# Three reciprocal square roots moved from GpSimd to VectorE in an attention and expert kernel

## The chip, the cores and the metric

The kernel runs on one core of a Trainium2 chip. Five engines work from five queues of their own, each strictly in its order: TensorE (PE, with weight loads as PEld), VectorE (DVE), ScalarE (ACT), GpSimd (POOL) and SyncE (SP), which issues DMAs. They meet by semaphores. The metric is the device time of one execution in microseconds, the median of three runs.

## What is computed

The input is x, 16 images of 128 channels by 32 x 32 places, float32. Each image goes through linear attention and then, place by place, through the two best of eight expert networks:

```python
x = x + conv_ref(_ln_c(x), W_qkv, W_out, b_out, g_norm, g_out)
t = to_tokens(x)
t = t + ffn_ref(_ln_t(t), gate_w, gate_b, W1, b1, W2, b2)
x = from_tokens(t, x)
# conv_ref: RMS norm, QKV product, softmax of q over head dims, of k over places,
#           context, output product, RMS norm
# ffn_ref:  softmax of the gate, the two best experts of each token,
#           sum of weight * (gelu(t @ W1 + b1) @ W2 + b2)
```

Three of these norms need one over a square root for each token: the joint layer and RMS norm ahead of QKV, the RMS norm behind the output product, and the layer norm ahead of the experts.

## The kernel before

An image is 1024 tokens, eight tiles of 128. Its work is written against slots: a list per engine (`PE_SLOT`, `ACT_SLOT`, `DVE_SLOT`, `POOL_SLOT`) gives each step a slot within the image, images follow every 42 slots (`PERIOD`, less for the first four by `PACE`), and each engine's program runs over all slots in order and emits what is due. So the slots set only the order on each engine; time comes from the waits. An image's steps reach over some 110 slots, so two or three images are in work at a time.

The attention steps of image n that matter here are these. VectorE takes statistics of the transposed input (`bn1`, `stats1`, L804 to L812). GpSimd makes r1, the first root (L460 to L463, slot 9). ScalarE scales the QKV products by r1 (L531 to L540), VectorE uses it in `inverse` (L693). After the output product ScalarE sums squares (L557 to L563); GpSimd adds an epsilon and makes r_rms (L464 to L469, slot 51); VectorE scales the output with it (`norm0` to `norm2`, L745 to L760), adds x, takes statistics again (`bn2`, `stats2`, L814 to L823); GpSimd makes r2 (L470 to L473, slot 64); VectorE uses it in the gate's logits and in the normalised rows. VectorE then picks two experts for each token and finds each row's place (`find_rows`).

GpSimd sends the rows: 16 indirect DMAs of 128 rows per image from slot 91 on (`send`, L484), which wait for the places of that image. Slot 91 of image n is slot 49 of image n+1 and slot 7 of image n+2, so the sends stand in GpSimd's queue among the roots of the next two images. Images form groups of two. For a group there are 23 blocks of 256 rows, 184 in all; SyncE loads the block's rows and its expert's weights, TensorE turns it, multiplies up and down, ScalarE does gelu, VectorE takes the result out of PSUM with the bias (`take_y`, L928 to L934), SyncE stores it. The down product of a block waits for the take-out of the block before it. Some two periods later GpSimd fetches an image's rows back with 16 indirect DMAs (`fetch`, L498), ScalarE weighs them, VectorE adds them, TensorE turns them, and SyncE stores the output. A fetch waits for its group's stores and, by its ring of buffers, for the additions of two images earlier. Fetches begin with image 0's, at slot 28 of image 6.

The order on GpSimd at one slot is that of this loop:

```python
for g in ticks():
    for n in range(BATCH):
        power(n, g)
        for i in range(2 * TILES):
            if g == at(n, POOL_SLOT["send"]) + SEND_STEP * i:
                send(n, i)
            if g == FETCH_SLOT[n][i]:
                fetch(n, i)
```

Of the kernel before, what the change touches and what calls it, by code (L numbers as in the profile page):

```python
# [58 lines left out]
            "q_shift": 28, "k_max": 29.5, "k_shift": 31.5, "q_sum": 36, "q_norm": 37.75, "ctx": 40.25, "mix": 44.5,  # L59
            "norm0": 54, "norm1": 55, "norm2": 56, "x1": 58, "bn2_0": 59.5, "bn2_1": 60.75, "stats2": 62,  # L60
            "logits": 66.75, "scores": 72.25, "xf0": 78, "xf1": 79.25, "pick": 83, "place": 87.5, "table": 89}
POOL_SLOT = {"r1": 9, "rms": 51, "r2": 64, "send": 91}
# [8 lines left out]

def at(n, slot):

    return START[n] + round(4 * PACE[n] * slot) / 4

# [55 lines left out]

def uses_before(q, r):

    return (q - r + RING - 1) // RING


def build(nc, x, w_qkv, w_out, b_out, g_norm, g_out, gate_w, gate_b, w1, b1, w2, b2, out):
# [7 lines left out]
    with ExitStack() as ctx:  # L145
# [18 lines left out]
        minus_half = sb("minus_half", [P, TILES])  # L164
        rms_eps = sb("rms_eps", [P, TILES])
# [33 lines left out]
        st1 = sb("st1", [P, 5, TILES])  # L199
        r1 = sb("r1", [P, TILES])  # L200
# [17 lines left out]
        ss = sb("ss", [P, 2, TILES])  # L218
        r_rms = sb("r_rms", [P, TILES])
# [3 lines left out]
        r2 = sb("r2", [P, TILES])  # L223
        xf_tok = sb("xf_tok", [P, XF_RING, TILES, CH])
# [41 lines left out]
        s_st1, s_r1 = sem("stats1_step"), sem("r1_done")  # L266
# [13 lines left out]
        s_rms, s_y, s_x1 = sem("rms_step"), sem("normed_out"), sem("x1_done")  # L280
        s_st2, s_r2, s_xf = sem("stats2_step"), sem("r2_done"), sem("xf_done")
# [17 lines left out]
        ST1, ST2, GATE, PLACE, PLAN = 5, 7, 15, 5, 17  # L299
        WREADY = 6  # L300
        POOL_CONSTS = 6 + EXPERTS
# [133 lines left out]
        def _(pool):  # L435
            pool.memset(ident[:, :], 0.0).then_inc(s_ident, 1)
            pool.memset(ones[:, :], 1.0).then_inc(s_const, 1)
            pool.memset(minus_half[:, :], -0.5).then_inc(s_const, 1)
            pool.memset(rms_eps[:, :], RMS_EPS).then_inc(s_const, 1)
# [65 lines left out]
            for g in ticks():  # L505
                for n in range(BATCH):
                    power(n, g)
# [7 lines left out]
        def _(act):  # L515
# [8 lines left out]
            def attention(n, g):  # L524
# [6 lines left out]
                for t in [t for t in range(TILES) if g == at(n, ACT_SLOT["qkv"] + 1.1 * t)]:  # L531
                    if t == 0:
                        act.wait_ge(s_r1, n + 1)
                        act.wait_ge(s_const, POOL_CONSTS)
                        wait(act, s_gate_x, n)
                        wait(act, s_c_mm, n)
                        wait(act, s_q_tr, n * 2)
                    act.wait_ge(s_qkv_mm, n * TILES + t + 1)
                    act.activation(qkv[:, t, 0:QKV], ab[:, BANK_OF[f"Q{t}"], 0:QKV], ACT.Copy,  # L539
                                   scale=r1[:, t:t + 1]).then_inc(s_qkv, 1)  # L540
# [16 lines left out]
                for h in [h for h in range(3) if g == at(n, ACT_SLOT[f"square{h}"])]:  # L557
                    if h == 0:
                        wait(act, s_rms, n * 2)
                    act.wait_ge(s_fin, n * 3 + h + 1)  # L560
                    for k, t in enumerate(F_TILES[h]):
                        act.activation(square[:, t, :], ab[:, BANK_OF[f"F{h}"], k * WIDE:k * WIDE + P], ACT.Square,  # L562
                                       accum_out=ss[:, 0, t:t + 1]).then_inc(s_ss, 1)  # L563
# [58 lines left out]
        def _(dve):  # L622
# [58 lines left out]
            def attention(n, g):  # L681
                for h in [h for h in range(2) if g == at(n, DVE_SLOT[f"bn1_{h}"])]:
                    dve.wait_ge(s_x_tok, n * 2 + h + 1)
                    if h == 0:
                        wait(dve, s_r1, n)
# [4 lines left out]
                if g == at(n, DVE_SLOT["stats1"]):  # L690
                    dve.wait_ge(s_st1, n * ST1 + 1)
# [434 lines left out]
```

## Time and profile before

| what | value |
|---|---|
| median of three runs | 1205.47 us (1203.48 to 1206.67) |
| profiled execution, its own time | 1207.57 us |
| span of that execution | 1205.8 us |
| TensorE, weight loads | 718.5 us (60%), 590.7 us (49%) |
| VectorE, ScalarE | 536.8 us (45%), 514.0 us (43%) |
| GpSimd | 591.6 us (49%) |
| DMA | 173.44 MB, mean 144 GB/s |

The profile is one execution. Busy time is the time in which an engine works on an instruction; idle time in front of an instruction is put down to what released it, where a semaphore tells. "Remote" and "another core or an unknown queue" mean that the profile found nobody who released it at that moment; there is no other core here. Ends of matmuls are modelled and not recorded. PEclk is the clock granted to TensorE as a share of full speed; its two levels are 1.2 and 2.4 GHz, so 0.50 is the lower one.

### The profile page before, as it was taken

What the parts mean: (1) busy time and instruction counts of PE and PEld (TensorE: products, weight loads), DVE (VectorE), ACT (ScalarE), POOL (GpSimd) and SP (SyncE); (2) the same over time, 40 slices, a digit from 0 to 9 for tenths busy, and PEclk for the clock granted to TensorE, in tenths of its full rate; (3) what the DMA queues carried; (4) which work ended last, traced back from release to release, by engine and by line L of the source; (5) the groups of instructions that cost most, each with busy time, mean ns of one, the idle gap of its engine ahead of it and who ended that gap; (6) DMA issues with size and microseconds to landing.
All of it is one profiled execution on the core that took longest, in us unless ns stands there. A gap on an engine that the chain in (4) does not pass through costs nothing.

```text
span 1205.8 us, 15263 instructions
## 1 busy us (share of the span) xinstructions
PE 718.5 (60%) x3979; PEld 590.7 (49%) x3979; DVE 536.8 (45%) x1839; ACT 514.0 (43%) x1382; POOL 591.6 (49%) x602
## 2 busy tenths in 40 slices
PE   4555387875838567683856638674664735371931
PEld 2444366663727455462745537463643634361820
DVE  4668555743726255451834336461644513020211
ACT  2333265643627254451735425462643523150642
POOL 1146744365472715656263744647165555436055
PEclk9777799996978768895987868697787967585965
DMA  7102446754644536553663546544463645372722
GB/s 178 57 18 81 138 140 179 218 155 137 201 125 129 161 116 187 153 166 93 181 192 109 165 126 192 146 140 135 138 191 101 190 129 174 110 237 71 238 92 66
DMA packets 120862, 173.44 MB, mean 144 GB/s; under 512 B 20792, under 2 KB 82888, under 8 KB 120776
## 3 DMA queue, kind: packets, MB, share of 16 engines
q1 hardware_dynamic: 103352, 138.65, 38.7%
q0 software_dynamic: 16384, 33.59, 9.8%
q8 instruction: 34, 0.56, 0.2%
q14 instruction: 52, 0.43, 0.1%
q10 hardware_dynamic: 1040, 0.21, 0.1%
HBM read 112.86 MB, written 62.14 MB: 145 GB/s over the span
## 4 chain that ended last, share of the span: by engine, by line
another core or an unknown queue 28%; PE 23%; DVE 14%; issue 13%; ACT 10%; POOL 7%; DMA 2%; SPq 1%; POOLq 0%; ACTq 0%; DVEq 0%
PE y_ps L1058 6%; PE h_ps L1048 6%; PE ab L981 3%; POOL y_rows L498 2%; PE ab L968 2%; PE ab L993 2%; ACT hid L594 2%; ACT y_rows L581 2%; POOL rows_in L484 2%; PE t_ps L1039 2%; POOL r L463 2%; DMA xb<-rows_in 1%; ACT square L562 1%; DVE yb L932 1%
## 5 line engine op out<-in xcount | busy, mean ns | idle before, releaser
L484 POOL DMA_INDIRECT rows_in<-xf_tok,row_of x256 | 256.7, 1003 | 357.6 <-issue 229.2
L1058 PE MATMUL y_ps<-wb,hid 128*128 128x128 f32 x1472 | 235.4, 311 | 265.6 <-DVE yb L932 178.6
L1058 PEld LDWEIGHTS y_ps<-wb,hid 128*128 128x128 f32 x1472 | 216.4, 221 | 303.1 <-issue 264.0
L498 POOL DMA_INDIRECT y_rows<-rows_out,row_back x256 | 249.1, 973 | 150.9 <-issue 77.1
L932 DVE TENSOR_TENSOR yb<-y_ps,wb 128x256 f32<-128x256 f32 x184 | 77.5, 421 | 426.0 <-remote 331.4
L1048 PE MATMUL h_ps<-xt,wb 128*128 128x256 f32 x736 | 219.8, 427 | 0.0
L594 ACT ACTIVATE hid<-h_ps,wb 128x256 f32<-128x256 f32 x368 | 159.9, 479 | 123.0 <-remote 55.8
L588 ACT ACTIVATE xt<-t_ps 128x256 f32<-128x256 f32 x184 | 71.4, 388 | 262.1 <-remote 191.5
L1048 PEld LDWEIGHTS h_ps<-xt,wb 128*128 128x128 f32 x736 | 149.1, 221 | 26.0 <-issue 6.0
L539 ACT ACTIVATE qkv<-ab,r 128x392 f32<-128x392 f32 x128 | 74.9, 590 | 188.6 <-remote 81.1
L981 PE MATMUL ab<-wqkv_t,x_sb 128*128 128x392 f32 x256 | 118.1, 581 | 23.8 <-DVE gate_f L756 18.1
L1039 PE MATMUL t_ps<-ident,xb 128*128 128x128 f32 x368 | 82.8, 312 | 42.6 <-issue 18.1
L581 ACT ACTIVATE y_rows<-y_rows,share 128x128 f32<-128x128 f32 x256 | 89.0, 407 | 23.9 <-DMA y_rows<-rows_out,row_back 23.4
L1039 PEld LDWEIGHTS t_ps<-ident,xb 128*128 128x128 f32 x368 | 52.1, 161 | 54.4 <-issue 42.7
L981 PEld LDWEIGHTS ab<-wqkv_t,x_sb 128*128 128x128 f32 x256 | 52.7, 225 | 47.7 <-DVE gate_f L756 21.1
L968 PE MATMUL ab<-ident,x_tok 128*128 128x128 f32 x128 | 23.1, 310 | 46.4 <-DVE x_tok L942 46.2
L993 PE MATMUL ab<-qkv 128*128 128x129 f32 x256 | 41.3, 328 | 9.3 <-ACT qkv L548 9.0
L993 PEld LDWEIGHTS ab<-qkv 128*128 128x128 f32 x256 | 38.8, 239 | 12.8 <-ACT qkv L548 11.8
L941 DVE TENSOR_TENSOR x_tok<-x_tok,y_rows 128x512 f32<-128x512 f32 x32 | 22.0, 688 | 48.7 <-ACT y_rows L581 48.6
L968 PEld LDWEIGHTS ab<-ident,x_tok 128*128 128x128 f32 x128 | 17.1, 160 | 52.1 <-DVE x_tok L942 50.4
L473 POOL TENSOR_TENSOR r<-st,minus_half 128x8 f32<-128x8 f32 x16 | 26.7, 1670 | 25.3 <-DVE st L823 25.1
L1015 PE MATMUL ab<-mix,q_ch 128*128 128x136 f32 x256 | 35.9, 281 | 2.6 <-DVE mix L742 1.9
(165 smaller groups left out, 925.7 us busy)
## 6 DMA issues: line engine op xcount, KB each, us to landing
wb<-experts SPq DMA_DIRECT2D x184, 321.0 KB
xb<-rows_in SPq DMA_DIRECT2D x184, 128.0 KB
rows_out<-yb SPq DMA_DIRECT2D x184, 128.0 KB
rows_in<-zeros SPq DMA_DIRECT2D x78, 128.0 KB, 2.2
x_sb<-in_x_dram SPq DMA_DIRECT2D x16, 512.0 KB
out_dram<-out_sb SPq DMA_DIRECT2D x32, 256.0 KB
rows_in<-xf_tok,row_of POOLq DMA_INDIRECT x256
y_rows<-rows_out,row_back POOLq DMA_INDIRECT x256
```

The lines of the kernel that those rows point to most:

```text
L484: pool.indirect_dma_start(out=rows_in[group_of(n) % 2], out_offset=bass.IndirectOffsetOnAxis(ap=row_of[:, n % X1_RING, k, t:t + 1], axis=0 ...
L498: pool.indirect_dma_start(out=y_rows[:, r, k, :], out_offset=None, in_=rows_out[p % OUT_BUFS][0:BLOCKS[p] * ROWS, :], in_offset=bass.Indir ...
L539: act.activation(qkv[:, t, 0:QKV], ab[:, BANK_OF[f"Q{t}"], 0:QKV], ACT.Copy, scale=r1[:, t:t + 1]).then_inc(s_qkv, 1)
L581: act.activation(y_rows[:, r, i, :], y_rows[:, r, i, :], ACT.Copy, scale=share[:, n % X1_RING, i, t:t + 1]).then_inc(s_scaled, 1)
L588: act.activation(xt[:, q % 2, :], t_ps[:, 0:ROWS], ACT.Copy).then_inc(s_xt, 1)
L594: act.activation(hid[:, q % 2, k, :], h_ps[:, q % 2, k * ROWS:(k + 1) * ROWS], ACT.Gelu, bias=wb[:, q % RING, B1_COL + k:B1_COL + k + 1]). ...
L932: dve.tensor_tensor(yb[:, q % RING, :, :], y_ps[:, 0:ROWS].rearrange("p (s c) -> p s c", c=CH), wb[:, q % RING, B2_COL:B2_COL + CH].unsque ...
L981: pe.matmul(claim(n, f"Q{t}")[:, 0:QKV], x_sb[:, n % 2, t * P:(t + 1) * P], wqkv_t[:, :], start=True, stop=True).then_inc(s_qkv_mm, 1)
L993: last = pe.matmul(bank[:, 0:P + 1], qkv[:, t, K_COL:V_COL], qkv[:, t, V_COL:QKV + 1], start=t == 0, stop=t == TILES - 1)
L1039: last = pe.transpose(t_ps[:, i * P:(i + 1) * P], xb[:, r, i, :], ident[:, :])
L1048: last = pe.matmul(h_ps[:, q % 2, k * ROWS:(k + 1) * ROWS], wb[:, r, k * P:(k + 1) * P], xt[:, q % 2, :], start=True, stop=True)
L1058: last = pe.matmul(y_ps[:, i * P:(i + 1) * P], hid[:, q % 2, k, i * P:(i + 1) * P], wb[:, r, HIDDEN + k * CH:HIDDEN + (k + 1) * CH], start ...
```

## The change

The three roots are worked out on VectorE instead, without the power operation. `guess` is five operations: the number's bits are shifted right and taken from a constant, and one step of Newton's kind follows. `improve` is five more. All but two of the ten are followed by a wait of VectorE on its own semaphore.

The root of image n's square sums and the root of image n+1's first statistics are worked out together, on 16 columns (`root_guess` and `root_end`, due at slots 50.5 and 50.75 of image n). The guess waits for the squares and for the statistics, and an add of the epsilon stands ahead of it. The first image's first root is alone (`root_first`), the last image's square sums too. The third root is at slots 62.25 and 62.75, behind `stats2`. The users of the roots wait for other semaphores and read other tiles; the order of the rest stays. `power` and its two constants are gone, so that GpSimd has only sends and fetches after its constants.

```diff
-POOL_SLOT = {"r1": 9, "rms": 51, "r2": 64, "send": 91}
+POOL_SLOT = {"send": 91}
+HALF_EXP = 1595932665.0
+NEWTON = (0.703952253 * 2.38924456, 0.703952253)
+def root_slot(n, part):
+    if n < 0:
+        return at(0, DVE_SLOT["root_first"])
+    own = at(n, DVE_SLOT[f"root_{part}"])
+    return own if n == BATCH - 1 else max(own, at(n + 1, DVE_SLOT["stats1"]) + 0.25)
...
-            def power(n, g):
-                if g == at(n, POOL_SLOT["r1"]):
-                    wait(pool, s_qkv, n * TILES)
-                    pool.wait_ge(s_st1, n * ST1 + ST1)
-                    pool.tensor_tensor(r1[:, :], st1[:, 4, :], minus_half[:, :], ALU.pow).then_inc(s_r1, 1)
-                if g == at(n, POOL_SLOT["rms"]):
-                    wait(pool, s_y, n * 3)
-                    pool.wait_ge(s_ss, (n + 1) * TILES)
-                    pool.tensor_tensor(ss[:, 1, :], ss[:, 0, :], rms_eps[:, :], ALU.add).then_inc(s_rms, 1)
-                    pool.wait_ge(s_rms, n * 2 + 1)
-                    pool.tensor_tensor(r_rms[:, :], ss[:, 1, :], minus_half[:, :], ALU.pow).then_inc(s_rms, 1)
-                if g == at(n, POOL_SLOT["r2"]):
-                    wait(pool, s_xf, n * 2)
-                    pool.wait_ge(s_st2, n * ST2 + ST2)
-                    pool.tensor_tensor(r2[:, :], st2[:, 3, :], minus_half[:, :], ALU.pow).then_inc(s_r2, 1)
...
-                        act.wait_ge(s_r1, n + 1)
+                        act.wait_ge(s_root, roots(n))
...
+                if n == 0 and g == root_slot(-1, "a"):
+                    root_first()
+                if g == root_slot(n, "a"):
+                    root_guess(n)
+                if g == root_slot(n, "b"):
+                    root_end(n)
...
-                        dve.wait_ge(s_rms, n * 2 + 2)
+                        dve.wait_ge(s_root, roots(n + 1))
...
+                if g == at(n, DVE_SLOT["root2_a"]):
+                    wait(dve, s_xf, n * 2)
+                    dve.wait_ge(s_st2, (n + 1) * ST2)
+                    guess(st2[:, 3, :], root2_y[:, :], root2_t[:, 0, :], s_r2, n * ROOT)
+                if g == at(n, DVE_SLOT["root2_b"]):
+                    dve.wait_ge(s_r2, n * ROOT + 5)
+                    improve(st2[:, 3, :], root2_y[:, :], root2_t[:, 0, :], root2_t[:, 1, :], r2[:, :], s_r2, n * ROOT)
...
+            def guess(v, y, t, step, base):
+                then(dve.tensor_scalar(t.bitcast(I32), v.bitcast(I32), 1, None, ALU.logical_shift_right), step, base + 1)
+                then(dve.tensor_scalar(y.bitcast(I32), t.bitcast(I32), -1.0, HALF_EXP, ALU.mult, ALU.add), step, base + 2)
+                then(dve.tensor_tensor(t, y, y, ALU.mult), step, base + 3)
+                then(dve.scalar_tensor_tensor(out=t, in0=t, scalar=-NEWTON[1], in1=v, op0=ALU.mult, op1=ALU.mult),
+                     step, base + 4)
+                dve.scalar_tensor_tensor(out=y, in0=t, scalar=NEWTON[0], in1=y, op0=ALU.add, op1=ALU.mult).then_inc(step, 1)
+            def improve(v, y, t, u, out, step, base):
+                then(dve.tensor_tensor(t, y, y, ALU.mult), step, base + 6)
+                then(dve.tensor_tensor(t, t, v, ALU.mult), step, base + 7)
+                then(dve.tensor_scalar(u, t, 0.375, -1.25, ALU.mult, ALU.add), step, base + 8)
+                then(dve.tensor_tensor(u, u, t, ALU.mult), step, base + 9)
+                dve.scalar_tensor_tensor(out=out, in0=u, scalar=1.875, in1=y, op0=ALU.add, op1=ALU.mult).then_inc(step, 1)
+            def root_guess(n):
+                k = root_rows(n)
+                if n < BATCH - 1:
+                    dve.wait_ge(s_st1, (n + 2) * ST1)
+                dve.wait_ge(s_ss, (n + 1) * TILES)
+                then(dve.tensor_scalar(spread[:, 1, :], ss[:, :], RMS_EPS, None, ALU.add), s_root, roots(n) + 1)
+                guess(spread[:, k, :], root_y[:, k, :], root_t[:, 0, k, :], s_root, roots(n) + 1)
+            def root_end(n):
+                k = root_rows(n)
+                dve.wait_ge(s_qkv, (n + 1) * TILES)
+                wait(dve, s_inverse, n + 1)
+                wait(dve, s_y, n * 3)
+                dve.wait_ge(s_root, roots(n) + 6)
+                improve(spread[:, k, :], root_y[:, k, :], root_t[:, 0, k, :], root_t[:, 1, k, :], root[:, k, :], s_root,
+                        roots(n) + 1)
```

## Rows read from the trace of the kernel before

**Rows 1.** Page, parts 1 and 4: busy time; the chain that ended last.
```profile
PE 718.5 (60%) x3979; PEld 590.7 (49%) x3979; DVE 536.8 (45%) x1839; ACT 514.0 (43%) x1382; POOL 591.6 (49%) x602
...
another core or an unknown queue 28%; PE 23%; DVE 14%; issue 13%; ACT 10%; POOL 7%; DMA 2%; SPq 1%; POOLq 0%; ACTq 0%; DVEq 0%
```

**Rows 2.** Waits: who for whom, us in total, times, longest.
```profile
DVE yb L932 <- remote: 331.4, 41, 30.5
```

**Rows 3.** Order of time on GpSimd, image 8's cycle: start, us, instruction [idle before].
```profile
521.16 1.00 POOL L484 DMA_INDIRECT rows_in<-xf_tok,row_of  x1 [13.64 <-issue]
...
524.86 0.20 POOL L467 TENSOR_TENSOR ss<-ss,rms_eps 128x8 f32<-128x8 f32 x1 [1.37 <-ACT square L562]
...
526.79 1.63 POOL L463 TENSOR_TENSOR r<-st,minus_half 128x8 f32<-128x8 f32 x1
...
542.33 1.67 POOL L473 TENSOR_TENSOR r<-st,minus_half 128x8 f32<-128x8 f32 x1
...
566.87 0.95 POOL L498 DMA_INDIRECT y_rows<-rows_out,row_back  x1 [0.30 <-issue]
```

**Rows 4.** Order of time: one block's down product, and its take-out.
```profile
553.66 2.04 PE L1058 MATMUL y_ps<-wb,hid 128*128 128x128 f32 x8 [3.13 <-issue]
...
571.42 0.42 DVE L932 TENSOR_TENSOR yb<-y_ps,wb 128x256 f32<-128x256 f32 x1 [10.01 <-remote]
```

**Rows 5.** L932 by stretch: length, busy (blocks), PEclk, DMA share, GB/s.
```profile
521.20:532.40 11.20, 1.26 (x3) 1.00 0.55 158
532.40:545.00 12.60, 0.42 (x1) 0.92 0.66 197
545.00:549.00 4.00, 0.42 (x1) 0.50 0.47 121
549.00:571.40 22.40, 0.42 (x1) 0.58 0.31 87
571.40:591.90 20.50, 2.53 (x6) 0.86 0.56 162
```

**Rows 6.** Chain in order of time: one root, six images apart.
```profile
386.24 1.68 POOL r_rms L469
...
805.08 1.68 POOL r_rms L469
```

**Rows 7.** Groups by line on GpSimd: busy us, mean ns | idle before.
```profile
L463 POOL TENSOR_TENSOR r<-st,minus_half 128x8 f32<-128x8 f32 x16 | 26.8, 1677 | 17.4 <-DVE st L812 17.3
L469 POOL TENSOR_TENSOR r_rms<-ss,minus_half 128x8 f32<-128x8 f32 x16 | 26.8, 1675 | 1.3
L473 POOL TENSOR_TENSOR r<-st,minus_half 128x8 f32<-128x8 f32 x16 | 26.7, 1670 | 25.3 <-DVE st L823 25.1
```

**Rows 8.** Order of time on VectorE: three small operations of the second statistics.
```profile
617.65 0.17 DVE L818 TENSOR_TENSOR st<-bn 128x8 f32<-128x8 f32 x1
617.86 0.17 DVE L819 TENSOR_SCALAR st<-st 128x8 f32<-128x8 f32 x1
617.94 0.17 DVE L820 TENSOR_SCALAR st<-st 128x8 f32<-128x8 f32 x1
```

**Rows 9.** Waits for the roots.
```profile
ACT qkv L539 <- POOL r L463: 27.6, 4, 11.9
...
DVE inverse L695 <- POOL r L463: 22.7, 13, 5.4
...
DVE gate_f L781 <- POOL r L473: 11.1, 3, 4.2
```

**Rows 10.** Order of time on GpSimd, image 15's cycle: first send, last fetch.
```profile
1002.13 1.00 POOL L484 DMA_INDIRECT rows_in<-xf_tok,row_of  x1 [15.19 <-issue]
...
1041.55 0.95 POOL L498 DMA_INDIRECT y_rows<-rows_out,row_back  x1 [0.31 <-issue]
```

**Rows 11.** L932 by stretch, as in the fifth group, in two unbroken streams.
```profile
1002.10:1009.10 7.00, 0.84 (x2) 0.86 0.77 242
1009.10:1047.40 38.30, 0.42 (x1) 0.59 0.42 122
...
1074.40:1112.80 38.40, 0.42 (x1) 0.56 0.41 115
```

More of the change, by code:

```diff
@@ L129, in wait, with roots @@
         eng.wait_ge(sem, value)
+def roots(n):
+    return 0 if n < 0 else 10 + 11 * n
 def uses_before(q, r):
@@ L198, in build @@
         bn1 = sb("bn1", [P, TILES, 6])
-        st1 = sb("st1", [P, 5, TILES])
-        r1 = sb("r1", [P, TILES])
+        st1 = sb("st1", [P, 4, TILES])
+        spread = sb("spread", [P, 2, TILES])
+        root = sb("root", [P, 2, TILES])
+        root_y = sb("root_y", [P, 2, TILES])
+        root_t = sb("root_t", [P, 2, 2, TILES])
         inverse = sb("inverse", [P, TILES])
@@ L223, in build @@
         r2 = sb("r2", [P, TILES])
+        root2_y = sb("root2_y", [P, TILES])
+        root2_t = sb("root2_t", [P, 2, TILES])
         xf_tok = sb("xf_tok", [P, XF_RING, TILES, CH])
@@ L539, in attention @@
                     act.activation(qkv[:, t, 0:QKV], ab[:, BANK_OF[f"Q{t}"], 0:QKV], ACT.Copy,
-                                   scale=r1[:, t:t + 1]).then_inc(s_qkv, 1)
+                                   scale=root[:, 0, t:t + 1]).then_inc(s_qkv, 1)
                 if g == at(n, ACT_SLOT["exp_q"]):
@@ L558, in attention @@
                     if h == 0:
-                        wait(act, s_rms, n * 2)
+                        act.wait_ge(s_root, roots(n))
                     act.wait_ge(s_fin, n * 3 + h + 1)
@@ L684, in attention @@
                     if h == 0:
-                        wait(dve, s_r1, n)
+                        wait(dve, s_root, roots(n - 1))
                     for t in range(h * HT, (h + 1) * HT):
@@ L691, in attention @@
                     dve.wait_ge(s_st1, n * ST1 + 1)
+                    wait(dve, s_inverse, n)
                     stats1(n * ST1)
+                if n == 0 and g == root_slot(-1, "a"):
[4 more added lines that the diff above has]
+                    root_end(n)
                 if g == at(n, DVE_SLOT["inverse"]):
-                    dve.wait_ge(s_r1, n + 1)
-                    dve.tensor_tensor(inverse[:, :], st1[:, 4, :], r1[:, :], ALU.mult).then_inc(s_inverse, 1)
+                    dve.wait_ge(s_root, roots(n))
+                    dve.tensor_tensor(inverse[:, :], spread[:, 0, :], root[:, 0, :], ALU.mult).then_inc(s_inverse, 1)
                 if g == at(n, DVE_SLOT["gx"]):
@@ L754, in attention @@
                             out=x1_tok[:, n % X1_RING, t, :], in0=bank[:, k * WIDE:k * WIDE + P],
-                            scalar=r_rms[:, t:t + 1], in1=g_out_bc[:, :], op0=ALU.mult, op1=ALU.mult)
+                            scalar=root[:, 1, t:t + 1], in1=g_out_bc[:, :], op0=ALU.mult, op1=ALU.mult)
                     dve.tensor_tensor(
@@ L758, in attention @@
                         bank[:, 0:count * WIDE].rearrange("p (t c) -> p t c", c=WIDE)[:, :, P:WIDE],
-                        r_rms[:, tiles[0]:tiles[0] + count].unsqueeze(2).broadcast_to((P, count, EXPERTS)),
+                        root[:, 1, tiles[0]:tiles[0] + count].unsqueeze(2).broadcast_to((P, count, EXPERTS)),
                         ALU.mult).then_inc(s_y, 1)
@@ L767, in attention @@
                         dve.wait_ge(s_x1, n + 1)
-                        wait(dve, s_r2, n)
+                        wait(dve, s_r2, n * ROOT)
                     for t in range(h * HT, (h + 1) * HT):
@@ new lines, in root_rows, with root_first @@
+            def root_rows(n):
+                return slice(1, 2) if n == BATCH - 1 else slice(0, 2)
+            def root_first():
+                dve.wait_ge(s_st1, ST1)
+                k = slice(0, 1)
+                guess(spread[:, k, :], root_y[:, k, :], root_t[:, 0, k, :], s_root, 0)
+                dve.wait_ge(s_root, 5)
+                improve(spread[:, k, :], root_y[:, k, :], root_t[:, 0, k, :], root_t[:, 1, k, :], root[:, k, :], s_root, 0)
+            def root_guess(n):
[5 more added lines that the diff above has]
+                guess(spread[:, k, :], root_y[:, k, :], root_t[:, 0, k, :], s_root, roots(n) + 1)
```

30 lines of the change are left out of this document (12 added, 18 removed).

## The prediction

> **What bounds the kernel now.** I read the page first. No engine is full: TensorE is busy 60% of the span, ScalarE 43%, VectorE 45%, GpSimd 49%, and the largest part of the chain that ended last is time that no engine of this core owns, 28% [rows 1]. So the time lies in waiting, and the next views ask where. The table of waits puts 331.4 us in 41 waits on one line: VectorE's take-out of an expert block (L932) waits for something that the profile cannot name [rows 2].
>
> GpSimd's order of time shows what runs then. Image 8's cycle (images count from 0) begins with its first send at 521.16. After two sends GpSimd waits for the squares (524.86), works out two roots until 528.42, sends 11 more, stops at 542.33 for the third root, sends the last 3 and goes straight on to 16 fetches; the last ends at 567.82 [rows 3]. The eight matmuls of one block start at 553.66 and take 2.04 us by the profile, so end at 555.70. The take-out that waits for nothing but them and an old store starts at 571.42 [rows 4], 3.6 us after GpSimd's last fetch. The table by stretch says the same in blocks: 3 blocks in the first 11.2 us, 1 in 12.6 us of sends, 1 in the 4.0 us after the pause for the third root, 1 in 22.4 us of fetches, then 6 in 20.5 us while GpSimd is idle, the first of which only lets go what was held [rows 5]. My reading: while GpSimd issues indirect DMAs without a pause, TensorE's results reach the other engines late, and a pause of some 2 us lets them through. What a cycle takes is then the held time plus the free time that the rest of its 11.5 blocks (184 over 16 images) and its attention need.
>
> A cycle lasts 69.8 us: (805.08 - 386.24) / 6, six images apart in the chain [rows 6].
>
> **What the change takes away.** On GpSimd, per image: three powers of 1.68, 1.68 and 1.67 us [rows 7] and one small add of 0.20 [rows 3], 5.2 us, 83.5 us over 16 images; 591.6 busy [rows 1] becomes about 508. With them go their waits, which stand in GpSimd's queue ahead of sends: for the squares, the first statistics and the second statistics. The sends themselves wait only for rows of an earlier stage, the fetches for rows long stored and for ring places two images old. So I expect 16 sends and 16 fetches in one piece.
>
> **What it adds to VectorE.** Per image 11 operations for the joint root (one add, five for the guess, five for the improvement) and 10 for the other, on 8 or 16 elements. The second statistics are the like: a step that waits for the one before costs 0.21 us (617.65 to 617.86), one that doesn't 0.08 [rows 8]. Nearly all the new ones wait: 11 x 0.205 = 2.3 us and 10 x 0.205 = 2.1 us per image, 4.4 us, some 70 us over 16 images if nothing hid any of it; busy time rises by 346 x 0.17 = 59 us to about 596. The Trainium skill says, in VectorE: DVE Perf Modes, The DRAIN you can't avoid, that a semaphore after each of a chain of operations costs nothing extra. The 0.08 against 0.21 us disagrees for operations this small; by the page the chains would be 21 x 0.17 = 3.6 us per image.
>
> Where do the 2.3 us lie? The joint root stands before the next block's take-out, the adding of fetched rows and the norms, and TensorE's next down product waits for that take-out. But in its place VectorE no longer waits for GpSimd: from the squares to the second root took 524.86 to 528.42, 3.6 us [rows 3], against 2.3 now. So it is worth between -1.3 us (3.6 less 2.3, VectorE had nothing else to do) and +2.3 (it had); +1.0 is my value, as VectorE waited here 22.7 us in 13 images, 1.7 each [rows 9], and the early ones have the long waits. The other root stands behind the second statistics, where VectorE next waits for TensorE's QKV products: 0 to 2.1, taken as 0; if that cover goes, it is 2.1. One clock recovery per cycle goes the other way: the granted clock is 0.50 in the 4 us after the pause and 1.00 before [rows 5], so the 4.0 us at the lower of its two levels, 1.2 GHz, cost up to 2; I take -1.0. VectorE's edits together: 0, ends -2.3 to +4.4.
>
> New waits: the first half of the joint root waits for ScalarE's squares and sits in VectorE's queue ahead of a take-out, the add of fetched rows and the norms; TensorE's down product and QKV products (which need the norms' banks) are behind those. GpSimd waited at the same point, so its date does not move.
>
> **What an unbroken stream costs.** The trace has one. Image 15 has no later image's roots in its stream: first send 1002.13, last fetch 1041.55 plus 0.95, so 32 DMAs in 40.4 us [rows 10]. In it 2 blocks pass in 7.0 us, then 1 in 38.3 us; a later run of 32 fetches passes 1 in 38.4 us [rows 11]. These blocks had no attention beside them, so the numbers are if anything kind.
>
> The new cycle of an image with fetches: the stream is 40.4 us and lets go 3.6 us later [rows 3, 4], so 44.0. Of this some 6 us pass freely (estimate from the 7.0 us above) with 6 / 11.2 x 3 = 1.6 blocks; the other 38 us pass 1, and 1 more at letting go; I add half a block for sends, which hold less hard than fetches (1 in 12.6 us against 1 in 22.4). That is 4.1 of 11.5 blocks after 44.0 us. The remaining 7.4 pass at 20.5 / 5 = 4.1 us each (6 passed, but the first was held work): 30.3 us. Sum 74.3, against 69.8: +4.5. Ends: with 5.1 blocks by 44 us it is 70.2 (+0.4); with 3.1 it is 78.4 (+8.6). I take +3.6 rather than +4.5, since part of the work held in the stream needs only VectorE (norms, sums, the joint root) and is done there.
>
> This holds for the 11 cycles with fetches: 11 x 3.6 = 40 us. The images before them have sends only. There the waits for GpSimd's roots go: 27.6 + 22.7 + 11.1 = 61.4 us in all [rows 9], of which 4 ScalarE waits and 3 gate waits must be early, and VectorE gets 7 x 4.4 = 31 us of its own and longer unbroken sends. Between -30 (61.4 less 31) and +15 (half of 31 exposed): 0 taken. The tail, in which no image is left, is untouched. 1207.6 (the profiled execution) + 40 = 1247.6; that execution is 2.1 above the median of the runs, so 1245.5.
>
> **The rivals.**
> A: faster. GpSimd's stream itself is what the other engines follow, and its end is what frees them, whatever passed before. Then the stream that ended at 567.82 after 46.7 us ends after 40.4, 6.3 us earlier, and the cycle shrinks by it: 11 x (6.3 less 1.0 of VectorE) = 58 us, 1147. For it: VectorE and ScalarE wait 61.4 us for the roots. Against: most of those waits are early, and an unbroken stream passes 1 block in 38 us. The Trainium skill, SBUF — State Buffer, Who interferes with whom, speaks for this rival: DMA never contends with a compute engine, and TensorE never waits on anyone. The trace does not agree: matmuls due at 555.70 are not seen until 571.42, and in a stream blocks pass at a fifth to a third of the free rate [rows 4, 5].
> B: no change. A pause passes just the work of its own length, so that what is held moves and does not grow: 1205, give or take 4. The first pause (3.6 us, with nothing held just before it) is of that kind; the second, 1.8 us long, was followed by a whole block in 4.0 us, which is why I don't believe it for both. That GpSimd still pauses, since a fetch waits for its ring, comes here too.
> C: slower by VectorE. If the 4.4 us stand on the path in every image: 16 x 4.4 = 70, 1276. Against: VectorE is busy 45%, and idle in each stream. It decides if its busy share in the free stretch passes 95%.
>
> **How the numbers follow.** Forecast 0.60, A 0.20, B 0.14, C 0.06. The forecast's own range goes with +1.5 to +6 per cycle, 1222 to 1272. The range that should hold 8 in 10 takes in B and C and the upper edge of A: 1175 to 1282. A run of this kernel tells 0.3%, 3.6 us, from no change: faster 0.20, same 0.14, slower 0.66.
>
> **What would show it.** GpSimd: 32 DMAs in 40.4 us from the first send on, in every later image. The wait of L932's successor for the unnamed cause grows from 331 towards 400 us; granted clock 0.5 to 0.6 in the last 35 us of each stream with 1 or 2 blocks in it; cycles of 72 to 76 us. GpSimd busy 508, VectorE 596. I am wrong if 4 or more blocks pass between the 6th us of a stream and its end, if cycles shorten to 65 us, or if VectorE stands above 95% between streams.

## The result and the profile after

The changed kernel takes 1331.08 us (median of ten runs, 1328.56 to 1333.06) against 1206.55 for the kernel before (ten runs, 1202.59 to 1214.34): a ratio of 1.1025, interval 1.1002 to 1.1048, so 10.3% slower. The forecast was 1245.5 with a range of 1175 to 1282: the direction is right, the size is less than a third of what came, and the time lies outside the range. The profiled execution of the changed kernel took 1333.48 us with a span of 1331.7, 125.9 more than the span of before.

The page of the changed kernel, its busy times and its chain, answers to [rows 1]:

```profile
PE 705.6 (53%) x3979; PEld 577.6 (43%) x3979; DVE 593.6 (45%) x2185; ACT 515.3 (39%) x1382; POOL 499.0 (37%) x536
...
another core or an unknown queue 33%; PE 27%; DVE 13%; issue 11%; ACT 9%; POOL 2%; DMA 1%; SPq 1%; POOLq 0%; DVEq 0%; ACTq 0%
```

GpSimd lost 92.6 us of work, VectorE gained 56.8 and still stands at 45%, and the part of the chain that nobody owns went from 28% to 33%. No engine came nearer to being full. The table of waits (who for whom, us in total, times, longest) answers to [rows 2]:

```profile
DVE yb L991 <- remote: 379.4, 28, 28.7
...
ACT xt L588 <- remote: 315.2, 25, 25.1
...
ACT qkv L539 <- DVE root L833: 23.7, 4, 11.4
```

The take-out of an expert block (L991, which was L932) waits 379.4 us for the unnamed cause, in fewer waits that are longer on average (13.6 us, 8.1 before). ScalarE's take-out of turned rows (L588), which also reads TensorE's results and waits for nothing but TensorE, waits 315.2 for it; in before it was 191.5. The last line is one of the waits for the roots [rows 9], now for VectorE: four early waits for r1 are nearly as long as they were.

What GpSimd does in image 8's cycle, in order of time (start, us, instruction, idle before), answers to [rows 3]:

```profile
585.31 1.00 POOL L485 DMA_INDIRECT rows_in<-xf_tok,row_of  x1 [42.27 <-DVE row_of L936]
...
604.83 0.95 POOL L485 DMA_INDIRECT rows_in<-xf_tok,row_of  x1 [0.31 <-issue]
606.09 0.97 POOL L499 DMA_INDIRECT y_rows<-rows_out,row_back  x1 [0.30 <-issue]
...
624.87 0.94 POOL L499 DMA_INDIRECT y_rows<-rows_out,row_back  x1 [0.30 <-issue]
```

That is 16 sends and 16 fetches without a gap over 0.31 us, 40.5 us from 585.31 to 625.81. One block's down product and take-out in this stream answer to [rows 4]; the first line is TensorE's, the second VectorE's:

```profile
609.52 2.05 PE L1117 MATMUL y_ps<-wb,hid 128*128 128x128 f32 x8 [10.36 <-issue]
...
630.76 0.42 DVE L991 TENSOR_TENSOR yb<-y_ps,wb 128x256 f32<-128x256 f32 x1 [19.53 <-remote]
```

By the profile the product is done at 611.57; its take-out starts 19.2 us later, 4.9 us after the last fetch.

The trace also records when each semaphore was updated, and this names what the views call remote: every one of the 379.4 us of L991 and of the 315.2 of L588 ended at an update of a semaphore of TensorE's matmuls, none at the landing of a DMA. From image 4's first send to image 15's, with GpSimd idle, these updates come 0.01 us after the end that the profile gives to the matmul. In the streams they come a median of 6.7 us after it and up to 36.3, while those of VectorE and ScalarE still come 0.01 us after the recorded ends there. In image 8's stream they come one at a time, for instance at 599.72, 608.93 and 613.14, and then eight between 630.64 and 631.01. By then TensorE had started further matmuls, by the profile from 622.99 on, so it did not stand still at this product.

The table of take-outs by stretch (length, busy, blocks in brackets, TensorE's clock, DMA share, GB/s) answers to [rows 5] and shows two cycles, image 7's from 503.0 and image 8's from 585.3:

```profile
503.00:509.10 6.10, 0.42 (x1) 1.00 0.69 217
509.10:523.30 14.20, 0.00 (x0) 0.64 0.31 102
523.30:542.90 19.60, 0.00 (x0) 0.50 0.33 90
542.90:545.90 3.00, 0.42 (x1) 0.50 0.09 22
545.90:585.30 39.40, 3.73 (x9) 0.90 0.57 160
585.30:593.10 7.80, 0.85 (x2) 0.90 0.45 135
593.10:606.10 13.00, 0.00 (x0) 0.50 0.49 142
606.10:625.80 19.70, 0.42 (x1) 0.50 0.28 74
625.80:631.20 5.40, 0.42 (x1) 0.69 0.37 98
631.20:660.30 29.10, 3.36 (x8) 1.00 0.59 174
```

In image 7's cycle one block passes at the start, none in the next 33.8 us, one when the stream lets go, and nine in the 39.4 us in which GpSimd is idle. Image 8's cycle is the better kind: four blocks by the end of the hold instead of two. The two kinds alternate through the kernel.

Where the 125.9 us went is read from the first sends of images 4 and 15:

```profile
262.53 0.95 POOL L485 DMA_INDIRECT rows_in<-xf_tok,row_of  x1 [43.02 <-DVE row_of L936]
...
1126.94 1.00 POOL L485 DMA_INDIRECT rows_in<-xf_tok,row_of  x1 [28.54 <-issue]
```

In before the second was at 1002.13 [rows 10] and the first at 245.07:

```profile
245.07 1.03 POOL L484 DMA_INDIRECT rows_in<-xf_tok,row_of  x1 [23.03 <-DVE row_of L877]
```

So the 11 cycles between them grew from 757.1 to 864.4 us, by 107.3; the stretch ahead of image 4 grew by 17.5; what follows image 15's first send grew by 1.1 (204.8 less 203.7).

### The profile page after: what moved, and what is told of

The parts are those of the page before. It is cut to its first block, busy times and chain, and to the rows that moved or that the text cites. A ratio compares the mean times of both kernels' runs of the same rounds, so it can differ in the third digit from the quotient of the medians.

```text
span 1331.7 us, 15574 instructions
## 1 busy us (share of the span) xinstructions
PE 705.6 (53%) x3979; PEld 577.6 (43%) x3979; DVE 593.6 (45%) x2185; ACT 515.3 (39%) x1382; POOL 499.0 (37%) x536
## 4 chain that ended last, share of the span: by engine, by line
another core or an unknown queue 33%; PE 27%; DVE 13%; issue 11%; ACT 9%; POOL 2%; DMA 1%; SPq 1%; POOLq 0%; DVEq 0%; ACTq 0%
PE y_ps L1117 7%; PE h_ps L1107 6%; PE ab L1040 6%; PE ab L1027 3%; POOL y_rows L499 2%; PE t_ps L1098 2%; PE ab L1052 2%; ACT hid L594 2%; ACT y_rows L581 1%; DVE q_stat L718 1%; ACT square L562 1%; DMA xb<-rows_in 1%; ACT qkv L548 1%; PE ab L1074 1%
## 5 line engine op out<-in xcount | busy, mean ns | idle before, releaser
L485 POOL DMA_INDIRECT rows_in<-xf_tok,row_of x256 | 252.0, 984 | 670.0 <-DVE row_of L936 383.9
L1117 PE MATMUL y_ps<-wb,hid 128*128 128x128 f32 x1472 | 226.5, 303 | 372.3 <-issue 185.2
L1117 PEld LDWEIGHTS y_ps<-wb,hid 128*128 128x128 f32 x1472 | 208.6, 214 | 409.2 <-issue 371.2
L991 DVE TENSOR_TENSOR yb<-y_ps,wb 128x256 f32<-128x256 f32 x184 | 77.2, 420 | 525.3 <-remote 379.4
L499 POOL DMA_INDIRECT y_rows<-rows_out,row_back x256 | 244.6, 956 | 152.5 <-issue 77.5
L588 ACT ACTIVATE xt<-t_ps 128x256 f32<-128x256 f32 x184 | 71.0, 386 | 385.7 <-remote 315.2
L1107 PE MATMUL h_ps<-xt,wb 128*128 128x256 f32 x736 | 213.4, 417 | 0.0
L1107 PEld LDWEIGHTS h_ps<-xt,wb 128*128 128x128 f32 x736 | 143.8, 213 | 24.0 <-issue 4.3
L1040 PE MATMUL ab<-wqkv_t,x_sb 128*128 128x392 f32 x256 | 121.4, 595 | 55.5 <-issue 38.7
L539 ACT ACTIVATE qkv<-ab,root 128x392 f32<-128x392 f32 x128 | 74.5, 590 | 86.3 <-PE ab L1040 55.4
L562 ACT ACTIVATE square<-ab 128x128 f32<-128x128 f32 x128 | 33.9, 282 | 40.2 <-remote 29.6
L1052 PEld LDWEIGHTS ab<-qkv 128*128 128x128 f32 x256 | 36.3, 226 | 16.4 <-ACT qkv L548 16.4
L760 DVE SCALAR_TENSOR_TENSOR x_tok<-ab,root,g_out_bc 128x128 f32<-128x128 f32 x128 | 37.1, 342 | 0.0
## 6 DMA issues: line engine op xcount, KB each, us to landing
xb<-rows_in SPq DMA_DIRECT2D x184, 128.0 KB
rows_out<-yb SPq DMA_DIRECT2D x184, 128.0 KB
rows_in<-zeros SPq DMA_DIRECT2D x78, 128.0 KB, 2.2
```

What stands on the lines that cost most here:

```text
L485: pool.indirect_dma_start(out=rows_in[group_of(n) % 2], out_offset=bass.IndirectOffsetOnAxis(ap=row_of[:, n % X1_RING, k, t:t + 1], axis=0 ...
L499: pool.indirect_dma_start(out=y_rows[:, r, k, :], out_offset=None, in_=rows_out[p % OUT_BUFS][0:BLOCKS[p] * ROWS, :], in_offset=bass.Indir ...
L991: dve.tensor_tensor(yb[:, q % RING, :, :], y_ps[:, 0:ROWS].rearrange("p (s c) -> p s c", c=CH), wb[:, q % RING, B2_COL:B2_COL + CH].unsque ...
L1040: pe.matmul(claim(n, f"Q{t}")[:, 0:QKV], x_sb[:, n % 2, t * P:(t + 1) * P], wqkv_t[:, :], start=True, stop=True).then_inc(s_qkv_mm, 1)
L1052: last = pe.matmul(bank[:, 0:P + 1], qkv[:, t, K_COL:V_COL], qkv[:, t, V_COL:QKV + 1], start=t == 0, stop=t == TILES - 1)
L1107: last = pe.matmul(h_ps[:, q % 2, k * ROWS:(k + 1) * ROWS], wb[:, r, k * P:(k + 1) * P], xt[:, q % 2, :], start=True, stop=True)
```

## The experiments

Two theories stood against each other. By the first (H in the expectations), an unbroken stream of GpSimd's indirect DMAs keeps TensorE's results from the other engines, and the powers with their waits had been its only breaks. By the second (V), the 21 operations per image on VectorE cost the time. Rivals inside the first ask what in the breaks mattered, and whether the held time only follows the number of DMAs. Each ratio below is against the kernel before on the same chip: the first four stand beside runs of it at 1160.62 us, the next four at 1202.81, the last four at 1205.06.

**The breaks put back, VectorE's operations kept.** The two halves of the break are then given alone: its waits, and its powers.

```diff
+            def pause(n, g):
+                if g == at(n, POOL_SLOT["r1"]):
+                    pool.wait_ge(s_st1, n * ST1 + ST1)
+                    pool.tensor_tensor(idle_out[:, 4 * n + 0, :], idle_in[:, :], minus_half[:, :], ALU.pow)
+                if g == at(n, POOL_SLOT["rms"]):
+                    pool.wait_ge(s_ss, (n + 1) * TILES)
+                    pool.tensor_tensor(idle_out[:, 4 * n + 1, :], idle_in[:, :], minus_half[:, :], ALU.add)
+                    pool.tensor_tensor(idle_out[:, 4 * n + 2, :], idle_in[:, :], minus_half[:, :], ALU.pow)
+                if g == at(n, POOL_SLOT["r2"]):
+                    pool.wait_ge(s_st2, n * ST2 + ST2)
+                    pool.tensor_tensor(idle_out[:, 4 * n + 3, :], idle_in[:, :], minus_half[:, :], ALU.pow)
...
                 for n in range(BATCH):
+                    pause(n, g)
```

> The changed kernel with GpSimd's three powers and its small add put back at their old slots with their old waits (squares, first and second statistics), on constant tiles; nobody reads the results, the roots still come from VectorE. Theory H (an unbroken stream of GpSimd's indirect DMAs holds TensorE's results back, and the powers were the pauses that let them through): the pauses are back, so 1207 to 1225 us, cycles of 70 to 71.5 us. Theory V (VectorE's added operations are on the path): nothing taken off VectorE, so 1331 us or more. GpSimd's own load can't explain a gain: it gets 83 us more to do.

Measured: 1146.67 us (1126.86 to 1154.35) beside 1160.62. Its four times lie 2.4% apart, so no ratio is taken from them; the same kernel was measured again, near the end of this section.

With the three waits alone (the four operations are left out of `pause`):

> The changed kernel with the three old waits of GpSimd alone (squares, first statistics, second statistics) at their old slots, without the powers. Theory H: the first pause shrinks to the wait for the squares (1.4 to 2 us instead of 5 to 6), the one for the second statistics to whatever is late there, so between the two kernels, 1240 to 1320 us. Theory G (it is not the length of the pause that counts but that GpSimd is tied to the progress of the others): near 1207. Theory V: 1331.

Measured: 1188.14 us, ratio 1.0197, interval 1.0095 to 1.0300. This is better than the range given for H, whose lower end is 1.028 of the kernel before, and not as good as G's 1207. In the 11 cycles from image 4 on, GpSimd stands still 18 times between two DMAs of a stream, for 1.1 to 4.8 us, with no operation in these breaks.

With the four operations alone, at the same places and without a wait:

> The changed kernel with the powers and the add back at their old slots but waiting for nothing, on constant tiles: fixed pauses of 3.6 us after two sends and of 1.7 us after thirteen. Theory H: most of the loss is made good, 1207 to 1260 us. Theory G: no tie to the others, so near 1331. Theory V: 1331 or more.

Measured: 1195.37 us, ratio 1.0259, interval 1.0130 to 1.0388.

By the medians either half alone gives back three quarters or more of the 10.3%: fixed breaks of 3.6 and 1.7 us that wait for nothing, and waits that break the stream where GpSimd comes too early. (The changed kernel was not measured on this chip; by its interval the second half may give back as little as six tenths.) So neither a tie to the other engines' progress nor the power itself is needed.

**VectorE's operations alone.** The kernel before, with the 21 operations per image at their slots, on tiles that nobody uses.

```diff
+                if g == at(n, DVE_SLOT["root_a"]):
+                    dve.wait_ge(s_ss, (n + 1) * TILES)
+                    then(dve.tensor_scalar(spare_v[:, 1, :], spare_one[:, :], RMS_EPS, None, ALU.add), s_spare_ops, n * 21 + 1)
+                    guess(spare_v[:, 0:2, :], spare_y[:, 0:2, :], spare_t[:, 0, 0:2, :], s_spare_ops, n * 21 + 1)
+                if g == at(n, DVE_SLOT["root_b"]):
...
```

> The kernel before, with GpSimd's powers as they were, and beside them the 21 small operations per image on VectorE at the changed kernel's slots, on constant tiles, their results read by nobody. Theory H: the stream keeps its pauses, VectorE's operations cost between 0 and 4.4 us per image, of which I took about 1: 1207 to 1225 us. Theory V: as the changed kernel, 1315 to 1335.

Measured: 1177.34 us (1171.55 to 1188.19), ratio 1.0110, interval 1.0006 to 1.0213. Its page shows the same load on VectorE as in the changed kernel:

```profile
PE 732.7 (62%) x3979; PEld 603.0 (51%) x3979; DVE 591.0 (50%) x2175; ACT 515.8 (44%) x1382; POOL 592.7 (50%) x604
```

So the operations cost about 1%, by the interval at most 2.1, where the change cost 10.3.

**The changed kernel again, on the chip of the next three.**

> The changed kernel itself, beside the next three on one chip, since another chip gave the kernel before 1160 us instead of 1206. All theories: 1.08 to 1.12 times the kernel before, cycles longer than the kernel before's by 7 to 11 us.

Measured: 1328.74 us, ratio 1.1057, interval 1.0984 to 1.1130. The loss is there again.

**Sends and fetches tied to the blocks.** Before each send and fetch GpSimd waits for the take-outs that are due two slots earlier.

```diff
+            def keep_pace(g):
+                due = sum(BLOCK_SLOT[q] + DOWN + TAKE_Y <= g - 2 for q in range(ALL_BLOCKS))
+                if due > paced[0]:
+                    pool.wait_ge(s_yb, due)
+                    paced[0] = due
...
+                            keep_pace(g)
                             send(n, i)
...
+                            keep_pace(g)
                             fetch(n, i)
```

> The changed kernel, in which GpSimd's every send and fetch waits first for the block take-outs that are due two slots earlier; no other work is added. Theory H (an unbroken stream holds TensorE's results): the stream breaks off by itself as soon as blocks are held, so below the pauses of e1, 0.85 to 0.98 of the kernel before. Theory T (the held time goes with the number of DMAs, however spaced): as the changed kernel, 1.05 or more. Theory V (VectorE's operations): 1.08 or more.

Measured: 1037.30 us, ratio 0.8596, interval 0.8531 to 0.8662: faster than both kernels by far, with the same 512 DMAs. The waits of its take-outs, and its take-outs by stretch over one cycle of 54.1 us:

```profile
DVE yb L1000 <- remote: 128.0, 34, 7.4
```

```profile
585.50:610.50 25.00, 2.46 (x6) 0.92 0.67 201
610.50:639.60 29.10, 2.52 (x6) 0.90 0.58 177
```

Twelve blocks pass in the cycle, evenly, and the unnamed wait is down from 379.4 to 128.0 us, none longer than 7.4. That held time goes with the number of DMAs has fallen: the number is the same.

**Fetches issued by SyncE.** They are plain DMAs of the same size there.

```diff
-                pool.indirect_dma_start(
-                    out=y_rows[:, r, k, :], out_offset=None, in_=rows_out[p % OUT_BUFS][0:BLOCKS[p] * ROWS, :],
...
+                sp.dma_start(y_rows[:, r, k, :], rows_out[p % OUT_BUFS][i * P:(i + 1) * P, :]).then_inc(s_fetched[r], 16)
```

> The changed kernel with the fetches issued by SyncE as plain DMAs of the same size and number into the same tiles (they bring rows in the order in which they lie and not the ones asked for, so the gather is left out); GpSimd only sends. Theory H, in the form that it is GpSimd's issuing that holds TensorE's results: nothing is held in the stretch of the fetches, cycles 15 us or more shorter than the changed kernel's, 0.85 to 0.95 of the kernel before. Rival D (the traffic of the rows itself, bytes and DMA engines, is in the way): the same bytes move, so as the changed kernel, 1.05 or more.

Measured: 1060.63 us, ratio 0.8815, interval 0.8743 to 0.8886. One cycle of its take-outs by stretch, the 16 sends in the first line and the fetches, now SyncE's, in the second:

```profile
559.50:579.80 20.30, 0.42 (x1) 0.66 0.48 151
579.80:619.90 40.10, 4.14 (x10) 0.91 0.67 200
```

Its sends are still one unbroken stream, and still let 1 block pass in 20.3 us at a clock of 0.66. Beside fetches of the same bytes from another queue blocks pass at the free pace, 4.0 us each. What holds is tied to GpSimd's indirect DMAs and not to the bytes moved. Who issues and how the rows are addressed changed together here; the two weren't separated.

**A power after every fourth send and fetch.** Eight breaks of 1.7 us per image, 128 powers in all, on the changed kernel.

```diff
+            def rest(n, k, i):
+                if i % 4 == 3:
+                    pool.tensor_tensor(idle_out[:, 8 * n + k, :], idle_in[:, :], minus_half[:, :], ALU.pow)
...
                             send(n, i)
+                            rest(n, i // 4, i)
...
                             fetch(n, i)
+                            rest(n, 4 + i // 4, i)
```

> The changed kernel with a pause after every fourth send and fetch: one power on constant tiles (1.7 us), eight per image, 13 us more for GpSimd, waiting for nothing. Theory H: each pause lets held results through, so better than the changed kernel in spite of 13 us more GpSimd work per cycle, 0.93 to 1.02 of the kernel before. Theory T or V: 1.10 or more.

Measured: 1025.70 us, ratio 0.8524, interval 0.8445 to 0.8603. GpSimd's order of time, and the take-outs of one cycle by stretch (sends, then fetches):

```profile
573.29 0.96 POOL L494 DMA_INDIRECT rows_in<-xf_tok,row_of  x1 [0.30 <-issue]
574.28 1.67 POOL L483 TENSOR_TENSOR idle_out<-idle_in,minus_half 128x8 f32<-128x8 f32 x1
576.14 1.03 POOL L494 DMA_INDIRECT rows_in<-xf_tok,row_of  x1 [0.20 <-issue]
```

```profile
569.40:597.00 27.60, 3.31 (x8) 0.94 0.67 209
597.00:623.80 26.80, 1.32 (x4) 0.75 0.45 137
```

The gain is larger than any range given for it. The breaks lengthen the sends from 20.5 to 27.6 us and let 8 blocks through in them instead of 1 or 2, so the cycle is 54.4 us. GpSimd has 244.6 us more to do than in the changed kernel (743.6 busy), and the kernel is some 300 us faster.

**The kernel before, tied to the blocks.** The edit of the tie, on the kernel with the roots on GpSimd.

> The kernel before, roots on GpSimd, with the tie of e6: every send and fetch waits for the block take-outs due two slots earlier. Theory H: held results go here too, 0.82 to 0.90 of the kernel before. Beside e6 (0.86) it says what the roots' place is worth once nothing is held: if VectorE's operations stand on the path, up to 70 us faster than e6, near 0.80; if they are hidden, within 2% of e6.

Measured: 1041.43 us, ratio 0.8651, interval 0.8580 to 0.8723, against 0.8596 (0.8531 to 0.8662) with the roots on VectorE. Once the stream is broken, it makes no difference that these runs can tell where the roots are worked out.

**Breaks as many, but short.** An add in place of each of the 128 powers.

```diff
-                    pool.tensor_tensor(idle_out[:, 8 * n + k, :], idle_in[:, :], minus_half[:, :], ALU.pow)
+                    pool.tensor_tensor(idle_out[:, 8 * n + k, :], idle_in[:, :], minus_half[:, :], ALU.add)
```

> As e8, but after every fourth send and fetch the 0.2 us add instead of the 1.7 us power. Theory H, in which held results need time to come through: the pause is too short, 1.02 to 1.11 of the kernel before. Rival S (any other instruction of GpSimd between its DMAs is enough, whatever its length): as e8, 0.85 to 0.90.

Measured: 1329.62 us, ratio 1.1047, interval 1.0934 to 1.1160: as slow as the changed kernel. GpSimd's order of time, and one cycle of take-outs by stretch (start, sends, fetches, rest):

```profile
584.06 0.96 POOL L494 DMA_INDIRECT rows_in<-xf_tok,row_of  x1 [0.30 <-issue]
585.04 0.21 POOL L483 TENSOR_TENSOR idle_out<-idle_in,minus_half 128x8 f32<-128x8 f32 x1
585.42 0.98 POOL L494 DMA_INDIRECT rows_in<-xf_tok,row_of  x1 [0.17 <-issue]
```

```profile
580.20:587.20 7.00, 0.84 (x2) 1.00 0.47 147
587.20:601.30 14.10, 0.27 (x1) 0.69 0.44 132
601.30:621.90 20.60, 0.15 (x1) 0.67 0.33 93
621.90:656.90 35.00, 3.79 (x9) 0.88 0.50 146
```

The same places, the same count: breaks of 0.21 us do nothing, breaks of 1.67 us bring 0.8524. The kind of operation changed with the length here; but the breaks of the waits alone and of the tie hold no operation at all and help too, so the length is the reading that fits all these runs. (The take-out that the second and third lines show is one, cut by the border.)

**The breaks put back, once more.** The first edit of this section.

> e1 once more, the changed kernel with GpSimd's powers, add and waits back and their results unread, on the chip of these runs. Theory H: 0.98 to 1.03 of the kernel before. Theory V: 1.08 or more.

Measured: 1192.98 us (1186.97 to 1197.66), ratio 0.9899, interval 0.9814 to 0.9983. One cycle, image 9's, of GpSimd (two breaks) and of the take-outs by stretch:

```profile
584.91 0.20 POOL L487 TENSOR_TENSOR idle_out<-idle_in,minus_half 128x8 f32<-128x8 f32 x1 [2.15 <-ACT square L580]
585.07 1.70 POOL L488 TENSOR_TENSOR idle_out<-idle_in,minus_half 128x8 f32<-128x8 f32 x1
...
605.43 1.70 POOL L491 TENSOR_TENSOR idle_out<-idle_in,minus_half 128x8 f32<-128x8 f32 x1 [2.75 <-DVE st L900]
```

```profile
580.40:593.20 12.80, 1.26 (x3) 1.00 0.73 220
593.20:611.20 18.00, 0.84 (x2) 0.81 0.62 190
611.20:631.70 20.50, 1.27 (x3) 0.77 0.54 155
631.70:650.00 18.30, 1.20 (x3) 0.69 0.33 95
```

The changed kernel with powers that nobody reads loses nothing against before; by its interval it is 0.2 to 1.9% faster. Eight blocks pass up to the end of the fetches, where image 9's cycle of the changed kernel passes one and image 8's, of the better kind, three. With the breaks back nothing of the 10.3% is left, and VectorE's operations are at least paid for by the waits for GpSimd's roots that they replace.

**Tie and breaks together.** The tie, and a power after every eighth send and fetch.

> The changed kernel with the tie of e6 and a 1.7 us power after every eighth send and fetch, four per image. If what e6 and e8 gain adds up: 0.82 to 0.85 of the kernel before, below both; if both take the same time back: 0.85 to 0.87.

Measured: 1018.30 us (1014.73 to 1021.79), ratio 0.8458, interval 0.8390 to 0.8527: the lowest ratio here, 15.4% under the kernel before. Its interval takes in the 0.8524 of the breaks alone, so that the two gains add up is not shown.

**One measure through the traces.** How long after a matmul's end, by the profile, does the update of its semaphore come? The longest delay that each trace records between the first sends of images 4 and 15 goes with the breaks and not with the number of DMAs, which is the same in all but the fourth:

| kernel | longest delay, us |
|---|---|
| before | 18.1 |
| changed | 36.3 |
| changed, short breaks (0.21 us) | 32.4 |
| changed, fetches from SyncE | 19.0 |
| changed, tied to the blocks | 9.5 |
| changed, tie and breaks | 6.9 |
| changed, breaks of 1.67 us after every fourth | 3.7 |

## Why the prediction was right in sign and wrong in size

**Right.** GpSimd's stream is unbroken and 40.5 us long (40.4 said) [rows 10]; GpSimd is busy 499.0 us (508 said), VectorE 593.6 (596 said); the wait for the unnamed cause is 379.4 us ("from 331 towards 400") [rows 2]; the clock granted in the last 35 us of a stream is 0.51 to 0.61 over the 11 streams (0.5 to 0.6 said), with 1 or 2 blocks in it, as said. The reason given, that the powers' breaks let held results through, is what the experiments show.

**The cycle, term by term.** The cycles were to take 72 to 76 us. Over the 11 cycles of the changed kernel, from a count of take-outs between first sends, the stream lets go after 43.8 us on average, 3.0 blocks have passed by then, and the other 8.55 take 34.8 us, 4.07 each. The forecast's sum was 44.0 us, 4.1 blocks, 7.4 left at 4.1 us. Two of its terms are right to 1%. The one that was mis-sized is the blocks that pass by the end of the hold: 4.1 where 3.0 did. That is worth 1.1 x 4.07 = 4.5 us; with the small differences of the other terms the cycle is 78.6 instead of 74.3.

Where did the 4.1 come from? From 1.6 blocks at the free pace in the first 6 us, 1 within, 1 at letting go and half a block for sends; the witness for the count is image 15's stream of before, which passed 2 at its start, 1 within and 1 at letting go [rows 11]. The changed kernel's cycles pass four in every second cycle, like image 15, and two in most of the others: one at the start, none in 33.8 us, one at letting go. The witness was one image of the better kind. The prediction called it "if anything kind" and then, instead of taking something off, added "half a block for sends, which hold less hard than fetches". That they do was read from a stretch of sends between two breaks [rows 3, 5]. Without breaks the sends of image 7 passed none in 14.2 us and those of image 8 none in 13.0.

**The discount.** From +4.5 the forecast went to +3.6 per cycle, since "part of the work held in the stream needs only VectorE". It would show as a faster pace behind the stream, and 4.07 instead of 4.1 us per block is 0.3 us per cycle at most; 0.9 was taken off. And a cycle of before was taken as 69.8, from six of them [rows 6]; over all 11 it is 68.8, another 1.0.

**The early images.** "0 taken", between -30 and +15; measured +17.5 ahead of image 4. The table by stretch of the changed kernel shows image 3's cycle there, the 16 sends and the rest:

```profile
198.70:219.60 20.90, 0.84 (x2) 0.75 0.52 157
219.60:262.50 42.90, 4.98 (x12) 0.92 0.60 172
```

Sends alone hold as hard: 2 blocks in 20.9 us. In before 8 blocks passed in the 30.8 us of the same image's sends, which had breaks among them:

```profile
189.60:220.40 30.80, 3.36 (x8) 0.94 0.61 182
```

The prediction put the waits that would go (61.4 us [rows 9]) against VectorE's added time and longer streams, and let them cancel. But ScalarE's four long waits didn't go (27.6 us for r1 before, 23.7 now), and the cost of the hold, which the forecast had priced for the later cycles, wasn't priced for these. Of the 17.5 us, 11.8 were lost in the cycles of images 2 and 3, the first with blocks in them; the other 5.6 were lost before any block, and no run shows by what.

**The sum.** The forecast was 40 us over the profiled execution, and 126 came. The missing 86: blocks in the stream 11 x 4.3 = 47, the discount 11 x 0.9 = 10, the cycle of before 11 x 1.0 = 11, the early images 17, the end 1.

**The range.** The text named an end of 78.4 us per cycle, with 3.1 blocks passed; 78.6 with 3.0 is what came. But the forecast's own range was then drawn at +6 per cycle instead of that end's +8.6, and the 8-in-10 range at 1282, with nothing added for the early images. With the text's own ends, 1207.6 + 11 x 8.6 + 15 = 1317, the range would still have ended 16 us short of the profiled execution's 1333.5, for the 9.8 per cycle that came and the early images lie just beyond both; but the bounds had been worked out and weren't used.

**VectorE.** A joint root of 11 operations was put at 2.3 us and the other at 2.1. The order of time on VectorE shows the other one, the first two and the last of its ten, and ahead of them two operations of the statistics:

```profile
633.39 0.17 DVE L878 TENSOR_SCALAR st<-st 128x8 f32<-128x8 f32 x1
633.47 0.16 DVE L879 TENSOR_SCALAR st<-st 128x8 f32<-128x8 f32 x1
...
634.01 0.17 DVE L820 TENSOR_SCALAR root_t<-st 128x8 int32<-128x8 int32 x1
634.21 0.17 DVE L821 TENSOR_SCALAR root_y<-root_t 128x8 int32<-128x8 int32 x1
...
636.04 0.17 DVE L833 SCALAR_TENSOR_TENSOR r<-root_t,root_y 128x8 f32<-128x8 f32 x1
```

From 634.01 to 636.21 it is 2.2 us, with a block's take-out between its two halves; the halves alone are 1.9. A step is 0.20 with a wait and 0.08 without, as said. The Trainium skill, VectorE: DVE Perf Modes, The DRAIN you can't avoid, found no extra cost for a semaphore between chained operations, on copies; for operations of 8 elements the trace disagrees again (0.20 against 0.08 us). The net 0 for VectorE's edits holds within what was measured: +1.1% for the operations with nothing taken away, -1.0% with the breaks kept.

**The rivals.** A (the end of the stream is what frees the others) falls: the stream is shorter, the cycle longer. B (a break passes just its own length) falls: 128 breaks of 1.7 us, 214 us of them, take some 300 us off the changed kernel. C (VectorE) falls by the two runs just named, and VectorE is busy 29.2 of 39.4 us behind image 7's stream and 24.7 of 29.1 behind image 8's, 74 and 85% and not 95.

**What stays open.** Why the updates of TensorE's semaphores come late while GpSimd issues indirect DMAs, and how long a break must be between 0.21 and 1.67 us, is not shown. The ends of matmuls are modelled, so it is not shown either whether a product itself is late or only the news of it. Nor was it separated in the run with SyncE's fetches whether the issuing engine or the addressing matters. The lower clock in the holds [rows 5] is part of the price but not told apart from it: the clock is 1.00 in the first 6.1 us of image 7's stream, while a block still passes, and lower only after. The eight matmuls of a product take 2.05 us at 609.52, in the hold, and 1.16 at 631.56, where the clock is 1.00: 0.9 us, beside a take-out that starts 19.2 us late.

## What to carry to other kernels

An engine that "only moves rows" is not free: look at what TensorE's readers wait for while it issues, and count the blocks that pass in its longest unbroken run, over several cycles and not in one witness. Before taking slow work out of such a queue, ask whether the work is what keeps the stream broken; and where a wait that no one owns ends just behind a run of GpSimd's DMAs, spread them, by tying each few to the progress of the engine that they disturb. Where a bound has been worked out, the range must reach it.

## What was not expected of the hardware

The size of what an unbroken stream costs, in the kernel before too: the tie alone took 13.5% off the kernel before, and the changed kernel ends 14.8% under it with 128 powers that nobody reads, 15.4% with tie and powers. GpSimd's indirect DMAs of some 1 us each, 0.3 us apart, let TensorE's results through a few at a time, up to 36.3 us late, where nothing lay between them; with 1.67 us between groups of four the longest delay was 3.7 us, and 0.21 us in the same places did nothing (1.1047 against 0.8524). Only TensorE's semaphores were late: those of VectorE and ScalarE came 0.01 us after the recorded ends in the same streams.

The Trainium skill, SBUF — State Buffer, Who interferes with whom, has it that a DMA never contends with a compute engine and that TensorE waits for nobody. In the changed kernel VectorE waited up to 28.7 us for TensorE's results, until the stream had ended; beside the fetches of the same bytes from SyncE's queue blocks passed at the free pace (0.8815). The page tells of ports, and the runs don't show that a port is the cause.
